# Eight-core transformer kernel: the second norm's root multiplied behind the up projections, a loaded centring matrix, and a new order on every engine

## The chip, the cores and the metric

The kernel runs on all eight cores of one Trainium2 chip. Each core has five engines that run their own instruction streams and wait for one another through semaphores: TensorE (PE in the profile, its weight loads PEld) for matmuls into PSUM, VectorE (DVE), ScalarE (ACT), GpSimd (POOL) and SyncE (SP), which here only issues DMAs. The metric is device time in microseconds of the slowest core, the median of several executions.

## The reference

Input x is 8 x 256 x 128 (batch, tokens, channels); each core computes one batch element. What is computed:

```python
xn = (x - mean) / sqrt(var + 1e-5)                      # over the 128 channels
y1 = attention(xn)            # 16 blocks of 16 tokens, one head, no scaling, biases
z = xn
for i in range(6):            # DEPTH
    # attn_layer: 16 heads of 64; q, k l2-normed per head, scaled, rotated;
    # local attention, windows of 32 tokens looking at their own and the previous one
    z = attn_layer(shift_tokens(z), Wqkv[i], q_scale[i], k_scale[i], Wo[i]) + z
    # ffn_layer: up to 2 x 341, value * gelu(gate), down to 128
    t = shift_tokens(z)
    mu = t.mean(-1); var = ((t - mu) ** 2).mean(-1)
    tn = (t - mu) / sqrt(var + 1e-5) * g[i] + bln[i]
    a, gate = split(tn @ W1[i] + b1[i])
    z = (a * gelu(gate)) @ W2[i] + b2[i] + z
out = x + y1 + z
```

`shift_tokens` takes the upper 64 channels from the token before. Everything is float32.

## The kernel before

**Layout.** Activations lie with channels on the 128 partitions and tokens along the free dimension. A *unit* u is one layer (u // 2) of one tile of 128 tokens (u % 2), so there are 12 units. The 16 heads of a unit are done in two *halves* h of 8 heads (512 columns). Names below carry (u, h).

**One unit.** `project(u, h, K|Q|V)` multiplies the tile by 512 columns of weights into one of two PSUM banks (keys use bank 0, queries bank 1, values bank h), and waits until that bank's previous content has been read. ScalarE squares keys and queries (`square`) and copies the raw queries (`copy_queries`); VectorE multiplies by the rotary cosines and, for keys, the sines (`rotate_cos`, `rotate_sin`), sums the squares per head (`sum_squares`) and takes the inverse root in eight small steps (`inverse_norms(u, h, steps)`); GpSimd multiplies the queries by the sines, adds, and multiplies by the inverse norm (`rotate_queries`, `add_keys`, `add_queries`, `norm_keys`, `norm_queries`). TensorE turns the results (`turn_keys`, `turn_queries`), ScalarE copies them out (`key_out`, `query_out`), TensorE writes the window's mask and adds the scores (`mask`, `score`: 32 small matmuls), VectorE takes the peak and subtracts it (`peaks`, `below_peak`), ScalarE takes the exponential (`numerators`), TensorE turns it, ScalarE copies it (`probs_out`), and TensorE mixes the values (`mix`). VectorE divides by the sum (`denominators`, `reciprocals`, `normalise`), TensorE turns (`turn_mixed`), ScalarE copies (`mixed_out`), TensorE projects out (`project_out`). The values go from PSUM to `vn` (`value_out`, ScalarE) and from there by eight or ten DMAs of SyncE into the windowed tile `v2`; `mix` waits for these.

**The second norm and the up projections.** `add_attention` adds the residual. `centre(u)` multiplies by I - 1/128 on TensorE, `square_centred` squares the result on ScalarE, `variance` averages it with a matmul, `variance_eps` adds epsilon on VectorE, `inverse_root` raises to -0.5 on GpSimd, `spread_root` spreads the row over all partitions with a matmul into the bank columns of the centred values. `scale_channels` has meanwhile multiplied the centred values by the channel gain into `xg`, and `normalise_channels` multiplies `xg` by the spread root into `xnT`, 128 columns plus one that holds the shift `ln_b`. `widen_gates` and `widen_values` multiply `xnT` by three parts of 114 rows of W1 each, into `stat_bank` and `ffn_bank`; in the first unit of a layer the extra column gives the shift's share, which `add_folded` adds to the bias. `gelu(u, f)` reads the gates from PSUM, `gated(u, f)` does (value + bias) * gate on VectorE, `narrow(u, f)` projects down, `add_ffn` adds the result to the stream. ScalarE changes its function table between Exp and Gelu twice a unit (`load_table`, line 625: a table load and one small activation).

**Order.** Every engine's order is written out by hand: a beginning, a loop `for s in range(2, 10)` (from 3 on ScalarE and VectorE) in which projections of unit s, the attention of unit s - 1 and the up and down projections of unit s - 2 are interleaved, and an end for units 9 to 11. Engines run in program order; a wait holds everything behind it on its engine.

**The start.** SyncE issues the loads of x, weights and rotary tables; ScalarE's queue that of the identity. VectorE clears half of `k2` and makes the centring matrix from the identity (line 1043, one `tensor_scalar`); GpSimd clears three window slots of `v2` and the other half of `k2`; ScalarE clears the other slots. `keep_busy(n, columns)` are matmuls whose result nobody reads.

## Time and profile before

| | |
|---|---|
| median of 3 runs | 278.33 us (278.15 to 278.49) |
| profiled execution | 278.99 us |
| span of its slowest core (6) | 276.8 us; all cores 272.2 to 276.8 |
| busy, core 6 | PE 254.3 (92%), PEld 173.1 (63%), DVE 218.3 (79%), ACT 194.0 (70%), POOL 163.9 (59%) |
| instructions | PE 2622, DVE 561, ACT 354, POOL 182 |
| chain that ended last | PE 42%, DVE 24%, issue 15%, ACT 12%, POOL 5% |
| DMA | 29.49 MB, mean 107 GB/s |

The span runs from a core's first to its last instruction; the execution's own time is 2.2 us longer. Busy times of matmuls are modelled and pipelined, so a busy TensorE is not one at its peak. The chain follows the work that ended last back through whatever released each step; "issue" is time in which the engine waited for nothing that the profile shows, which includes waits for DMAs whose landing it can't place.

### The profile page before, as it was taken

The page shows a single profiled execution, that of the slowest core. Times are in us where ns is not written, and L with a number is a line of the kernel's source. Part 1 is how long each engine was busy: PE and PEld are TensorE (multiplying, and loading weights), DVE is VectorE, ACT ScalarE, POOL GpSimd, SP SyncE. Part 2 cuts the span into 40 slices and gives each one's busy share as a digit, 9 for nine tenths or more (in the row PEclk, how much of TensorE's full clock was granted, in tenths as well). Part 3 has the DMA queues.
Part 4 walks back from the last instruction along what each step waited for, and adds up shares of the span by engine and source line. Part 5 has one row for each costly group of instructions (what it writes and reads, how often), then busy time and mean ns, then how long its engine had stood idle before and what let it go on. Part 6 is the DMA issues. An engine that isn't in the chain of part 4 may idle for free.

```text
span 276.0 us, 7570 instructions; the slowest of 8 cores (272.2 to 276.8 us)
## 1 busy us (share of the span) xinstructions
PE 254.3 (92%) x2622; PEld 173.1 (63%) x2622; DVE 218.3 (79%) x561; ACT 194.0 (70%) x354; POOL 163.9 (59%) x182
## 2 busy tenths in 40 slices
PE   6968799999999999999999999999999999899696
PEld 4644567576577576577577567567667657466474
DVE  5498887897897897897897897896897897885633
ACT  5667568769768768768768768768768758568541
POOL 7578747267467467468468368378377565547000
PEclk9999999999999999999999999999999999999999
DMA  6932562824732633734705725804725703301400
GB/s 148 280 130 50 121 179 69 188 74 95 169 81 64 163 107 84 182 81 113 193 28 120 144 84 124 191 16 106 173 69 129 200 3 82 74 0 42 99 11 10
DMA packets 17894, 29.49 MB, mean 107 GB/s; under 512 B 3008, under 2 KB 5184, under 8 KB 17856
## 3 DMA queue, kind: packets, MB, share of 16 engines
q1 hardware_dynamic: 17424, 28.85, 42.4%
q8 instruction: 21, 0.34, 0.5%
q10 hardware_dynamic: 432, 0.16, 0.2%
q14 instruction: 17, 0.14, 0.2%
HBM read 17.07 MB, written 0.13 MB: 62 GB/s over the span
## 4 chain that ended last, share of the span: by engine, by line
PE 42%; DVE 24%; issue 15%; ACT 12%; POOL 5%; DMA 1%; DVEq 1%; ACTq 0%; POOLq 0%
PE proj L1309 16%; PE turn L1295 9%; PE score L1356 5%; ACT sq L555 4%; DVE on L929 4%; ACT L625 3%; DVE rsin L879 3%; DVE rcos L870 2%; POOL qkr L438 2%; PE mix L1385 2%; DVE root_p L844 2%; DVE den L914 2%; PE stats L1429 2%; POOL rcos L431 2%; DVE root_h L846 1%
## 5 line engine op out<-in xcount | busy, mean ns | idle before, releaser
L1309 PE MATMUL proj<-wqkv,x_attn 128*128 128x512 f32 x144 | 77.8, 625 | 4.4 <-ACT sq L555 3.8
L431 POOL TENSOR_TENSOR rcos<-rcos,rsin 128x512 f32<-128x512 f32 x24 | 30.4, 1268 | 26.3 <-DVE rsin L879 22.6
L447 POOL TENSOR_TENSOR rsin<-q_raw,tables 128x512 f32<-128x512 f32 x24 | 30.5, 1270 | 22.5 <-ACT q_raw L562 22.5
L555 ACT ACTIVATE sq<-proj 128x512 f32<-128x512 f32 x48 | 28.6, 598 | 15.5 <-DVE rsin L879 6.5
L870 DVE TENSOR_TENSOR rcos<-proj,tables 128x512 f32<-128x512 f32 x48 | 32.8, 686 | 7.7 <-PE proj L1309 7.7
L454 POOL TENSOR_TENSOR rcos<-rcos,rsin 128x512 f32<-128x512 f32 x24 | 30.5, 1272 | 11.3 <-DVE root_h L840 9.7
L461 POOL TENSOR_TENSOR qkr<-rcos,rnorm 128x512 f32<-128x512 f32 x24 | 25.0, 1042 | 17.9 <-DVE rnorm L849 11.5
L585 ACT ACTIVATE k<-turn 64x512 f32<-64x512 f32 x48 | 28.3, 590 | 6.5 <-PE turn L1295 5.6
L1385 PEld LDWEIGHTS mix<-v,pT 128*32 128x32 f32 x768 | 19.8, 109 | 19.0 <-issue 11.2
L1295 PE MATMUL turn<-ident,qkr 128*128 128x128 f32 x192 | 30.0, 279 | 1.4 <-ACT k L585 0.5
L856 DVE TENSOR_REDUCE ssum<-sq 128x16 f32<-128x1024 f32 x24 | 29.2, 1218 | 2.6 <-issue 1.4
L625 ACT ACT_TABLE_LOAD x23 | 29.5, 1283 | 0.4
L1309 PEld LDWEIGHTS proj<-wqkv,x_attn 128*128 128x128 f32 x144 | 22.1, 192 | 12.1 <-issue 10.5
L1385 PE MATMUL mix<-v,pT 128*32 128x128 f32 x768 | 25.9, 275 | 3.5 <-issue 2.9
L438 POOL TENSOR_TENSOR qkr<-rcos,rnorm 128x512 f32<-128x512 f32 x24 | 25.1, 1045 | 4.3 <-DVE rnorm L849 3.6
L1356 PE MATMUL score<-k,qT 128*32 128x128 f32 x768 | 25.9, 275 | 1.3 <-ACT k L585 0.4
L1407 PE MATMUL ffn<-oT,wo 128*128 128x128 f32 x192 | 25.6, 283 | 1.4 <-ACT oT L614 1.4
L1295 PEld LDWEIGHTS turn<-ident,qkr 128*128 128x128 f32 x192 | 21.3, 141 | 7.5 <-POOL qkr L438 4.4
L1407 PEld LDWEIGHTS ffn<-oT,wo 128*128 128x128 f32 x192 | 23.2, 191 | 3.3 <-ACT oT L614 2.4
L1356 PEld LDWEIGHTS score<-k,qT 128*32 128x32 f32 x768 | 19.8, 109 | 6.2 <-issue 4.9
L605 ACT ACTIVATE pT<-turn 128x512 f32<-128x512 f32 x24 | 14.3, 597 | 10.4 <-PE turn L1295 9.7
L614 ACT ACTIVATE oT<-turn 128x512 f32<-128x512 f32 x24 | 14.3, 596 | 10.0 <-PE turn L1295 10.0
(116 smaller groups left out, 464.8 us busy)
## 6 DMA issues: line engine op xcount, KB each, us to landing
wqkv<-in_Wqkv_dram SPq DMA_DIRECT2D x36, 256.0 KB, 4.7
v<-vn SPq DMA_DIRECT2D x72, 128.0 KB, 2.4
wo<-in_Wo_dram SPq DMA_DIRECT2D x12, 256.0 KB, 5.3
v<-vn SPq DMA_DIRECT2D x36, 64.0 KB, 2.0
w<-in_W_dram SPq DMA_DIRECT2D x6, 342.0 KB, 5.5
w<-in_W_dram SPq DMA_DIRECT2D x6, 192.0 KB, 4.6
rotary<-in_rotary_dram SPq DMA_DIRECT2D x2, 160.0 KB, 7.3
rotary<-in_rotary_dram SPq DMA_DIRECT2D x2, 128.0 KB, 5.0
```

Of the source, the lines that this page charges most:

```text
L431: nc.gpsimd.tensor_tensor(rcos[:, h, K], rcos[:, h, K], rsin[:, h, K], ALU.add).then_inc(k_added[h], 1)
L438: nc.gpsimd.tensor_tensor(heads(qkr[:, h, K]), heads(rcos[:, h, K]), by_head(of_one(rnorm[:, h], K)), ALU.mult).then_inc(k_ready[h], 1)
L447: nc.gpsimd.tensor_tensor(halves(rsin[:, h, Q]), halves(q_raw[:, h])[:, :, ::-1, :], rotary_table(u, Q, 1), ALU.mult).then_inc(q_rotated_s ...
L454: nc.gpsimd.tensor_tensor(rcos[:, h, Q], rcos[:, h, Q], rsin[:, h, Q], ALU.add).then_inc(q_added[h], 1)
L555: nc.scalar.activation(sq[:, h, i], proj_bank[i][:, :], ACT.Square).then_inc(squared[i][h], 1)
L625: nc.scalar.activation(unused[:, column:column + 1], minus_half[:, 0:1], function).then_inc(table_loads, 1)
L870: nc.vector.tensor_tensor(halves(rcos[:, h, i]), halves(proj_bank[i][:, :]), rotary_table(u, i, 0), ALU.mult).then_inc(rotated_cos[i][h], 1)
L1295: return nc.tensor.transpose(out, in_, ident[:, :])
L1309: nc.tensor.matmul(proj_bank[h if i == V else i][:, :], x_attn[:, tokens(u)], wqkv[:, layer(u) % 2, h, i], start=True, stop=True).then_inc ...
L1356: last = nc.tensor.matmul(score_bank[rows, p * P:(p + 1) * P], qT[:, h, p, rows], window_keys(t, w, h, p), start=False, stop=True, skip_gr ...
L1385: last = nc.tensor.matmul(mix_bank[rows, p * P:(p + 1) * P], pT[:, h, p, rows], v2[:, t * TWIN + w, :, h, p * DIM_HEAD:(p + 1) * DIM_HEAD] ...
L1407: last = nc.tensor.matmul(ffn_bank[:, 0:P], wo[:, layer(u), h, p], oT[:, h, p], start=(h == 0 and p == 0), stop=(h == 1 and p == PAIRS - 1))
```

## The change

1. `scale_channels` writes `xnT` directly, and `normalise_channels` is gone: the up projections no longer wait for the root. The root is spread into `mix_bank`, copied to the SBUF tile `spread` by ScalarE (`spread_out`), and VectorE multiplies the projected gates (`scale_gates`, PSUM to SBUF) and values (`scale_values`, PSUM to PSUM) by it, 114 x 384 each. Gelu reads its input from SBUF. The variance goes to `mix_bank` too.
2. The centring matrix is an input, loaded on ScalarE's queue ahead of the identity. The windows and vectors are loaded on SyncE's queue. The memset of `k2`'s second half is split between GpSimd and VectorE. ScalarE clears one slot of `v2` ahead of the first squares instead of two. Key weights are loaded and used ahead of query weights. The first `keep_busy` is five matmuls of 128 columns instead of three of 256.
3. All four engines' orders are written anew. On TensorE the gates' projections stand ahead of the root's spread, values of half 1 are projected ahead of half 0 with the turn of keys before them, and the mask of the next unit moves behind the values' projections. On ScalarE the Gelu table load moves from ahead of `mixed_out` to ahead of `square_centred`, and `square(s, 0, K)` ahead of `probs_out(s - 1, 0)`. On GpSimd `norm_queries(s, 0)` and `inverse_root` move behind `add_queries(s, 1)`.

```diff
+            for i in (K, Q):
+                load_first(0, i)
+                sp.dma_start(rotary[:, i, 0:ANGLES + DIM_HEAD], rotary_d[:, i, 0:ANGLES + DIM_HEAD]).then_inc(loaded_rotary[i], 16)
+            load_first(1, K)
+            load_first(1, Q)
+            sp.dma_start(windows[:, :, :], windows_d).then_inc(loaded_windows, 16)
             sp.dma_start(wT[:, :, :], wqkvT_d).then_inc(loaded_first, 16)
+            sp.dma_start(vectors[:, :], vectors_d).then_inc(loaded_vectors, 16)
+            load_first(0, V)
+            load_first(1, V)
...
-            nc.gpsimd.memset(k2[:, 1], 0.0).then_inc(k2_zeroed[1], 1)
+            nc.gpsimd.memset(k2[:, 1, 1], 0.0).then_inc(k2_zeroed[1], 1)
...
             for s in range(2, 10):
+                norm_keys(s - 1, 1)
+                layer_tables(s - 1)
                 add_keys(s, 0)
                 rotate_queries(s, 0)
                 add_queries(s, 0)
-                norm_queries(s, 0)
                 norm_keys(s, 0)
                 rotate_queries(s, 1)
+                add_queries(s, 1)
+                norm_queries(s, 0)
                 inverse_root(s - 1)
-                add_queries(s, 1)
                 norm_queries(s, 1)
                 add_keys(s, 1)
-                norm_keys(s, 1)
-                layer_tables(s)
...
+            def spread_out(u):
+                if live(u):
+                    act.wait_ge(rstd_spread, u + 1)
+                    wait_unit_before(act, gates_scaled, u)
+                    wait_unit_before(act, values_scaled, u)
+                    nc.scalar.activation(spread[:, :], mix_bank[:, 0:P], COPY).then_inc(spread_ready, 1)
...
-                    act.wait_ge(gates_done, u + 1)
-                    wait_unit_before(act, h_ready, u * NF)
+                    act.wait_ge(gates_scaled, u + 1)
                     act.wait_ge(gate_bias_ready, layer(u) + 1)
-                    nc.scalar.activation(gate[0:PART, f], stat_bank[0:PART, f * (P + 1):f * (P + 1) + P], ACT.Gelu,
+                    nc.scalar.activation(gate[0:PART, f], gate[0:PART, f], ACT.Gelu,
...
+            act.dma_start(centring[:, :], centring_d).then_inc(loaded_centring, 16)
             act.dma_start(ident[:, :], identity_d).then_inc(loaded_ident, 16)
...
             for s in range(3, 10):
+                square(s - 1, 0, Q)
+                numerators(s - 2, 1)
+                copy_queries(s - 1, 0)
+                probs_out(s - 2, 1)
+                mixed_out(s - 2, 0)
+                copy_queries(s - 1, 1)
+                mixed_out(s - 2, 1)
+                square(s - 1, 1, Q)
+                square(s - 1, 1, K)
+                load_table(s - 2, ACT.Gelu)
                 square_centred(s - 2)
+                key_out(s - 1, 0)
                 value_out(s - 1, 0)
-                key_out(s - 1, 0)
                 value_out(s - 1, 1)
+                spread_out(s - 2)
                 query_out(s - 1, 0)
                 gelu(s - 2, 0)
                 gelu(s - 2, 1)
...
                 query_out(s - 1, 1)
                 numerators(s - 1, 0)
                 key_out(s - 1, 1)
+                square(s, 0, K)
                 probs_out(s - 1, 0)
-                square(s, 0, K)
-                square(s, 0, Q)
-                numerators(s - 1, 1)
-                copy_queries(s, 0)
-                probs_out(s - 1, 1)
-                load_table(s - 1, ACT.Gelu)
-                mixed_out(s - 1, 0)
-                copy_queries(s, 1)
-                mixed_out(s - 1, 1)
-                square(s, 1, Q)
-                square(s, 1, K)
...
-            load_table(9, ACT.Gelu)
             mixed_out(9, 0)
             copy_queries(10, 1)
+            mixed_out(9, 1)
             square(10, 1, Q)
-            mixed_out(9, 1)
             square(10, 1, K)
+            load_table(9, ACT.Gelu)
             square_centred(9)
+            value_out(10, 0)
             key_out(10, 0)
-            value_out(10, 1)
-            query_out(10, 0)
-            value_out(10, 0)
+            spread_out(9)
             gelu(9, 0)
             gelu(9, 1)
             gelu(9, 2)
+            query_out(10, 0)
+            value_out(10, 1)
...
-                    nc.vector.tensor_scalar(xg[:, :], stat_bank[:, STAT], vec("ln_g", layer(u)), None,
-                                            ALU.mult).then_inc(xg_ready, 1)
+                    nc.vector.tensor_scalar(xnT[:, layer(u), 0:P], stat_bank[:, STAT], vec("ln_g", layer(u)), None,
+                                            ALU.mult).then_inc(xnT_ready, 1)
...
-            def normalise_channels(u):
-                if live(u):
-                    dve.wait_ge(rstd_spread, u + 1)
-                    dve.wait_ge(xg_ready, u + 1)
-                    nc.vector.tensor_tensor(xnT[:, layer(u), 0:P], xg[:, :], stat_bank[:, STAT], ALU.mult).then_inc(xnT_ready, 1)
+            def by_part(bank, at):
+                return bank[0:PART, at:at + NF * (P + 1)].rearrange("p (f c) -> p f c", f=NF)[:, :, 0:P]
+            def spread_scale():
+                return spread[0:PART, :].rearrange("p (o c) -> p o c", o=1).broadcast_to([PART, NF, P])
+            def scale_gates(u):
+                if live(u):
+                    dve.wait_ge(gates_done, u + 1)
+                    dve.wait_ge(spread_ready, u + 1)
+                    wait_unit_before(dve, h_ready, u * NF)
+                    nc.vector.tensor_tensor(gate[0:PART], by_part(stat_bank, 0), spread_scale(), ALU.mult).then_inc(gates_scaled, 1)
+            def scale_values(u):
+                if live(u):
+                    dve.wait_ge(values_done, u + 1)
+                    dve.wait_ge(spread_ready, u + 1)
+                    nc.vector.tensor_tensor(by_part(ffn_bank, VALUES), by_part(ffn_bank, VALUES), spread_scale(),
+                                            ALU.mult).then_inc(values_scaled, 1)
...
-            dve.wait_ge(loaded_ident, 16)
-            nc.vector.tensor_scalar(centring[:, :], ident[:, :], -1.0 / DIM, None, ALU.add).then_inc(centring_ready, 1)
+            nc.vector.memset(k2[:, 1, 0], 0.0).then_inc(k2_zeroed[1], 1)
...
+            for s in range(2, 10):
+                scale_values(s - 2)
                 add_folded(s - 2, 0)
                 gated(s - 2, 0)
                 gated(s - 2, 1)
...
                 below_peak(s - 1, 0)
                 add_ffn(s - 2)
                 denominators(s - 1, 0)
+                reciprocals(s - 1, 0)
+                rotate_sin(s, 0)
                 rotate_cos(s, 0, K)
-                rotate_sin(s, 0)
                 peaks(s - 1, 1)
                 below_peak(s - 1, 1)
-                reciprocals(s - 1, 0)
                 sum_squares(s, 0)
                 normalise(s - 1, 0)
                 denominators(s - 1, 1)
-                inverse_norms(s, 0, (0,))
+                inverse_norms(s, 0, (0, 1))
                 reciprocals(s - 1, 1)
-                inverse_norms(s, 0, (1,))
+                inverse_norms(s, 0, (2,))
                 rotate_cos(s, 0, Q)
-                inverse_norms(s, 0, (2,))
+                inverse_norms(s, 0, (3,))
                 normalise(s - 1, 1)
                 rotate_cos(s, 1, K)
-                inverse_norms(s, 0, (3, 4, 5, 6, 7))
+                inverse_norms(s, 0, (4, 5, 6, 7))
                 rotate_sin(s, 1)
                 rotate_cos(s, 1, Q)
                 add_attention(s - 1)
                 sum_squares(s, 1)
-                inverse_norms(s, 1, (0, 1))
+                inverse_norms(s, 1, (0,))
+                scale_channels(s - 1)
                 variance_eps(s - 1)
-                inverse_norms(s, 1, (2,))
-                scale_channels(s - 1)
-                inverse_norms(s, 1, (3,))
-            normalise_channels(8)
-            inverse_norms(9, 1, (4, 5, 6, 7))
-            add_folded(8, 1)
+                inverse_norms(s, 1, (1, 2, 3, 4, 5, 6))
+                add_folded(s - 1, 1)
+                inverse_norms(s, 1, (7,))
+                scale_gates(s - 1)
...
-                    pe.wait_ge(xg_ready, u + 1)
-                    nc.tensor.matmul(stat_bank[:, STAT], rstd[:, :].broadcast_to([P, P]), ident[:, :],
+                    nc.tensor.matmul(mix_bank[:, 0:P], rstd[:, :].broadcast_to([P, P]), ident[:, :],
...
-            keep_busy(3, 2 * P)
+            keep_busy(5, P)
             pe.wait_ge(loaded_x, 16)
-            pe.wait_ge(centring_ready, 1)
+            pe.wait_ge(loaded_centring, 16)
...
             for s in range(2, 10):
-                project_out(s - 2, 1)
-                project(s - 1, 0, V, (s - 1, 1, K))
-                centre(s - 2)
-                turn_keys(s - 1, 0, (s - 2, 1, K))
-                variance(s - 2)
-                project(s - 1, 1, V, (s - 1, 1, Q))
-                spread_root(s - 2)
-                turn_queries(s - 1, 0, (s - 1, 0, K))
-                widen_gates(s - 2)
-                widen_values(s - 2)
-                score(s - 1, 0)
-                narrow(s - 2, 0)
-                turn_queries(s - 1, 1, (s - 1, 0, Q))
-                narrow(s - 2, 1)
-                narrow(s - 2, 2)
-                mask(s - 1, 1)
-                turn_keys(s - 1, 1, (s - 1, 1, Q))
                 project(s, 0, K, (s - 1, 0, V))
                 turn_probs(s - 1, 0, (s - 2, 1, MIXED))
                 score(s - 1, 1)
                 project(s, 0, Q, (s - 1, 1, V))
                 mix(s - 1, 0)
-                mask(s, 0)
                 turn_probs(s - 1, 1, (s - 1, 0, PROBS))
                 project(s, 1, K, (s, 0, K))
                 mix(s - 1, 1)
...
                 project(s, 1, Q, (s, 0, Q))
                 turn_mixed(s - 1, 1, (s - 1, 0, MIXED))
                 project_out(s - 1, 0)
...
+                project_out(s - 1, 1)
+                turn_keys(s, 0, (s - 1, 1, K))
+                project(s, 1, V, (s, 1, Q))
+                centre(s - 1)
+                project(s, 0, V, (s, 1, K))
+                variance(s - 1)
+                widen_gates(s - 1)
+                turn_queries(s, 0, (s, 0, K))
+                spread_root(s - 1)
+                widen_values(s - 1)
+                mask(s, 0)
+                score(s, 0)
+                narrow(s - 1, 0)
+                turn_queries(s, 1, (s, 0, Q))
+                narrow(s - 1, 1)
+                narrow(s - 1, 2)
+                mask(s, 1)
+                turn_keys(s, 1, (s, 1, Q))
...
             keep_busy(1, HALF, turn_bank[0])
+            widen_gates(11)
             spread_root(11)
             keep_busy(1, 2 * P, turn_bank[0])
```

## Rows read from the trace of the kernel before

**Rows 1.** Spans and mean granted TensorE clock of three of the eight cores.

```profile
core 0: 275.2 us, clock 1.000
...
core 6: 276.8 us, clock 1.000
core 7: 272.2 us, clock 1.000
```

**Rows 2.** Stretch; busy us of PE, PEld, DVE, ACT, POOL; clock, DMA, GB/s; core 6.

```profile
135.00:157.00 22.00, 21.43 (x248) 14.52 (x247) 18.38 (x48) 16.59 (x31) 13.57 (x15) 1.00 0.45 123
```

**Rows 3.** Timeline of the start, core 6: start, us, engine, instruction, idle before.

```profile
3.61 1.92 DVE L1043 TENSOR_SCALAR centring<-ident 128x128 f32<-128x128 f32 x1 [0.61 <-DMA ident<-in_identity_dram]
3.64 1.81 POOL L471 MEMSET k<- 128x2048 f32 x1
...
10.02 3.43 PE L1309 MATMUL proj<-wqkv,x_attn 128*128 128x512 f32 x4
```

**Rows 4.** The same of core 0.

```profile
3.40 0.38 DVE L1043 TENSOR_SCALAR centring<-ident 128x128 f32<-128x128 f32 x1 [0.40 <-DMA ident<-in_identity_dram]
...
8.28 3.78 PE L1309 MATMUL proj<-wqkv,x_attn 128*128 128x512 f32 x4
```

**Rows 5.** The same of core 7.

```profile
7.43 1.99 PE L1309 MATMUL proj<-wqkv,x_attn 128*128 128x512 f32 x4
```

**Rows 6.** Timeline of one period of the loop, core 6.

```profile
131.65 1.02 PE L1309 MATMUL proj<-wqkv,x_attn 128*128 128x512 f32 x2
...
143.23 1.10 PE L1309 MATMUL proj<-wqkv,x_attn 128*128 128x512 f32 x2 [0.20 <-ACT sq L555]
...
144.59 0.28 ACT L619 ACTIVATE windows<-stats 128x128 f32<-128x128 f32 x1 [1.50 <-PE stats L1416]
...
145.62 0.55 POOL L467 TENSOR_TENSOR rstd<-veps,minus_half 128x1 f32<-128x1 f32 x1 [0.53 <-DVE veps L951]
...
146.22 0.49 PE L1429 MATMUL stats<-ident,rstd 128*128 128x128 f32 x2
...
146.75 0.29 DVE L958 TENSOR_TENSOR xnT<-xg,stats 128x128 f32<-128x128 f32 x1 [0.78 <-PE stats L1429]
...
147.09 0.91 PE L1439 MATMUL stats<-xnT,w 128*114 128x128 f32 x6
...
148.04 0.89 ACT L633 ACTIVATE gate<-stats,b 114x128 f32<-114x128 f32 x3 [0.20 <-PE stats L1439]
...
148.59 1.08 PE L1356 MATMUL score<-k,qT 128*32 128x128 f32 x32
...
148.94 1.28 ACT L625 ACT_TABLE_LOAD   x1
...
150.24 0.20 ACT L625 ACTIVATE unused<-minus_half 128x1 f32<-128x1 f32 x1
...
151.21 0.39 PE L1343 MATMUL score<-windows,ident 128*128 128x512 bf16 x1 [0.24 <-ACT qT L594]
...
151.65 0.66 PE L1295 MATMUL turn<-ident,qkr 128*128 128x128 f32 x4
...
152.14 1.02 PE L1309 MATMUL proj<-wqkv,x_attn 128*128 128x512 f32 x2
```

**Rows 7.** Groups by line and shape: xcount, busy us, mean ns, idle before.

```profile
L454 POOL TENSOR_TENSOR rcos<-rcos,rsin 128x512 f32<-128x512 f32 x24 | 30.6, 1273 | 11.4 <-DVE root_h L840 9.7 <-DVE rcos L870 1.4
...
L438 POOL TENSOR_TENSOR qkr<-rcos,rnorm 128x512 f32<-128x512 f32 x24 | 25.1, 1046 | 4.3 <-DVE rnorm L849 3.6
...
L929 DVE TENSOR_TENSOR on<-mix,rden 128x512 f32<-128x512 f32 x24 | 16.4, 685 | 4.6 <-PE mix L1385 4.6
...
L1038 DVE TENSOR_TENSOR acc<-acc,ffn 128x256 f32<-128x256 f32 x1 | 0.4, 414 | 0.0
```

**Rows 8.** Timeline, core 6: the first value mix of unit 10.

```profile
239.91 1.08 PE L1385 MATMUL mix<-v,pT 128*32 128x128 f32 x32 [1.48 <-issue]
```

**Rows 9.** Timeline, core 6: the spread of the last unit's root.

```profile
270.50 0.49 PE L1429 MATMUL stats<-ident,rstd 128*128 128x128 f32 x2
```

More of the change, by code:

```diff
@@ L88, in shape_constants @@
     return {n: np.ascontiguousarray(a, dtype=f) for n, a in
-            {"windows": windows, "identity": np.eye(P)}.items()}
+            {"windows": windows, "identity": np.eye(P), "centring": np.eye(P) - 1.0 / DIM}.items()}
 def at_least(eng, sem, value):
@@ L169, in layers_kernel @@
         oT = sb("oT", [P, 2, PAIRS, P])
-        xg = sb("xg", [P, P])
+        spread = sb("spread", [P, P])
         unused = sb("unused", [P, 2 * UNITS])
@@ L476, in _ @@
                                         ALU.pow).then_inc(rstd0_ready, 1)
-            for i in (Q, K):
+            for i in (K, Q):
                 pool.wait_ge(loaded_rotary[i], 16)
@@ L704, in _ @@
             probs_out(0, 1)
+            copy_queries(1, 1)
+            mixed_out(0, 0)
             square(1, 1, Q)
-            mixed_out(0, 0)
-            copy_queries(1, 1)
+            square(1, 1, K)
             mixed_out(0, 1)
-            square(1, 1, K)
+            value_out(1, 0)
             load_table(0, ACT.Gelu)
@@ L748, in _ @@
                 key_out(s - 1, 1)
+                square(s, 0, K)
                 probs_out(s - 1, 0)
-                square(s, 0, K)
-                square(s, 0, Q)
-                numerators(s - 1, 1)
-                copy_queries(s, 0)
-                probs_out(s - 1, 1)
-                load_table(s - 1, ACT.Gelu)
-                mixed_out(s - 1, 0)
-                copy_queries(s, 1)
-                mixed_out(s - 1, 1)
-                square(s, 1, Q)
-                square(s, 1, K)
+            square(9, 0, Q)
+            numerators(8, 1)
+            copy_queries(9, 0)
+            probs_out(8, 1)
+            mixed_out(8, 0)
+            copy_queries(9, 1)
+            mixed_out(8, 1)
+            square(9, 1, Q)
+            square(9, 1, K)
+            load_table(8, ACT.Gelu)
             square_centred(8)
+            key_out(9, 0)
             value_out(9, 0)
-            key_out(9, 0)
             value_out(9, 1)
+            spread_out(8)
             query_out(9, 0)
@@ L797, in _ @@
             key_out(10, 1)
+            copy_queries(11, 0)
+            square(11, 0, Q)
             probs_out(10, 0)
             square(11, 0, K)
-            square(11, 0, Q)
-            copy_queries(11, 0)
             numerators(10, 1)
@@ L1143, in _ @@
-            scale_channels(1)
-            for s in range(3, 10):
-                normalise_channels(s - 2)
-                inverse_norms(s - 1, 1, (4, 5, 6, 7))
-                add_folded(s - 2, 1)
+            scale_gates(0)
+            inverse_norms(1, 1, (6, 7))
+            for s in range(2, 10):
+                scale_values(s - 2)
                 add_folded(s - 2, 0)
@@ L1421, in variance @@
                     pe.wait_ge(sqc_ready, u + 1)
-                    nc.tensor.matmul(ffn_bank[:, P:P + 2], sqc, mean[:, 0:2], start=True, stop=True).then_inc(var_done, 1)
+                    pe.wait_ge(normed[1], u + 1)
+                    nc.tensor.matmul(mix_bank[:, P:P + 2], sqc, mean[:, 0:2], start=True, stop=True).then_inc(var_done, 1)
             def spread_root(u):
@@ L1608, in _ @@
             project(10, 1, Q, (10, 0, Q))
-            mask(10, 0)
             turn_mixed(9, 1, (9, 0, MIXED))
```

324 lines of the change are left out of this document (146 added, 178 removed).

## The prediction

> **What bounds the kernel now.** I read the spans of the cores first [rows 1]: the time is that of the slowest core, 276.8 us of span in an execution of 278.99 us, so 2.2 us lie around the span; the median of the runs shown, 278.33, is 0.66 lower, and I sum against the median. Cores 0 and 7 do the same work in 275.2 and 272.2.
>
> The timelines of the start say why [rows 3, 4]. On core 6 VectorE starts the centring matrix at 3.61 and needs 1.92 us for an instruction that takes 0.38 on core 0. On core 6 a GpSimd memset of 1.81 us starts 0.03 later, and VectorE is done 0.08 after it; on core 0 it had finished before. The first projection starts at 10.02 there and at 8.28 on core 0: 1.74 apart, and the spans are 1.6 apart. Core 7 [rows 5] starts it at 7.43 and has four records in 1.99 us, where core 6 needs 3.43 and core 0 3.78: TensorE at its 2.4 GHz level there, at 1.2 GHz here, though the mean granted clock reads 1.000 for all three [rows 1].
>
> The middle is a loop whose periods are alike: from one projection of keys of half 0 (131.65) to the next (152.14) are 20.49 us, eight times [rows 6]. By the busy times of such a stretch [rows 2] TensorE has 21.43 of 22 us, VectorE 18.38, ScalarE 16.59, GpSimd 13.57. TensorE runs in program order, so what it waits for sets the period: the squared keys ahead of the first value projection (0.20 by the row, some 0.29 from start to start), the root's spread (about 0.20), the mask of half 1 (0.24 by the row; it needs the scores taken below their peak, which start when the scores of half 0 are done at 149.67), and the last turn of keys. The chain of waits goes around through these and is given to no one engine. So the question is what each edit does to these four places, counted from t = 0 at 131.65.
>
> **The start.** The centring matrix now comes by DMA, ahead of the identity, and VectorE's instruction is gone. The identity had landed by 3.40 on core 0 and 3.61 on core 6 (VectorE waited for nothing else), so the matrix should land then, and the input, with 64 KB more in front, a few tenths later than now. The bounds: nothing, if the input lands only when VectorE is done now (5.53), and 1.74 us, the whole lag of core 6 behind core 0. I take 1.5, near the upper end, since on core 0, where VectorE was done at 3.78, everything behind it came 1.74 earlier: the input was there. The Trainium skill, SBUF — State Buffer, section Who interferes with whom, says that VectorE's copy and tensor_scalar in two-port mode and GpSimd hold a shared pair of ports in turn and block each other fully. By it all of the excess, 1.92 less 0.38, is this lock, and the new half memset on VectorE meets none; the sum would be 1.54 instead of 1.5.
> The keys' projection ahead of the queries' lets VectorE begin one projection earlier, but the squares that release the second pair still follow the queries; the first value mix waits for value copies whose place in ScalarE's order is unchanged. I count that 0. The first units: ScalarE's Gelu there waited for the folded bias, which now lies ahead of scaling, and a value projection fills a wait before the second output projection. Laid out in order this gives 0.7 earlier at the loop's first projection; between 0 and 1, I take 0.5.
>
> **The loop, VectorE.** Removed: the product with the root, 0.29 and its wait of 0.78 [rows 6]. Added: two products of 114x384 from PSUM. No such instruction is in the trace; it lies between 128x256 (0.41) and 128x512 (0.685) [rows 7], so 0.55 by the line between them. The second also writes PSUM, which VectorE never does before; below by 0.41, above by 0.685, I take 0.55. Net +0.81 a unit, VectorE at 17.1 + 0.8 = 17.9 of 20.49: not the bound by itself.
>
> **The loop, TensorE up to the spread of the root.** Before it stand the same instructions as before, plus the gates' projections (two groups, 147.09 to 148.59, so 0.75 each) and the turn of queries (0.49, as from 151.65 to 152.14) [rows 6]. The mask moved from the first half was in a wait, its removal gives nothing. Swapping the values and turning the keys first hides the wait for squared keys (−0.29); the root is no longer waited for (−0.20) if GpSimd has it: it now comes behind a key norm, a rotation, an addition and a query norm (1.04, 1.27, 1.27, 1.04, then 0.55) [rows 6, 7], back to back from t = 10.2 to about 15.2. In the first half a root step moved ahead of the queries' cosine delays the second query projection by 0.10. The spread starts at 14.57 + 1.24 − 0.29 − 0.20 + 0.10 = 15.42, and GpSimd is ready 0.2 before it.
>
> **Behind the spread.** 0.53 until others see it (146.22 to 146.75), the ScalarE copy 0.28 as its 128x128 square [rows 6], and a handover of 0.06: VectorE scales the gates from 16.27 to 16.82, the three Gelus (0.89) run to 17.77, before 17.28: 0.49 later. The table load with its small activation (1.28 + 0.20) ends at 19.26, the copy of queries of half 1 (0.60) at 19.88, the turn of keys starts at about 19.98, the next projection at 20.47. Before they were 20.00 and 20.49. What ScalarE gave up is an idle stretch of some 0.5 behind its load. The other route: the copy of queries of half 0 goes behind the spread's copy and ends at 16.71, scores start at 16.84 (before 16.94), their peak is behind the last gated product on VectorE, which ends at 18.18, and so the mask is at 19.57 (before 19.56). Two routes close within 0.1 of the old period. **Eight periods: 0**, by bounds of 0.25 either way a period, 2 us in all: below, the three waits of 0.2 to 0.3 that the order could give back one of; above, VectorE's two products at 0.685 (0.27 more).
>
> The Gelu load goes from ScalarE's wait ahead of the mixed copies to right before the centred square. There ScalarE idled 1.50 us [rows 6] and the load and its activation take 1.48; hidden, with nothing to spare if the centring came earlier. The load begins 0.01 after the last Gelu ended and the small activation follows 0.02 after it [rows 6]. The Trainium skill, ScalarE: Activation LUTs, section What ACT_TABLE_LOAD costs, adds a drain of about 1.38 us, 2.66 in all for each switch. By the rows the move costs 0; by the rule it would put the centred square about 1 us later in every unit, a rival below.
>
> **The end.** The values of unit 10 are copied behind the Gelus, about 0.45 later; the mix that stood 1.48 us for their spreading over DMA [rows 8] stands longer (+0.45). Against that the keys of unit 11 are normed about a microsecond earlier, with VectorE's cosines and GpSimd's additions ahead of the norms: the last scores come 0.35 earlier, net −0.8 behind the mix. In the last unit the root's spread stands behind 0.97 us of dummy matmuls and the gates' projections, 0.75; it started at 270.50 [rows 9] and goes to 271.2 or so; scaling, Gelu and gating then follow one another, a third of a microsecond late in all (+0.35). Sum 0, by bounds of 1 either way.
>
> **Sum.** −1.5 − 0.5 + 0 + 0 = −2.0: 278.3 − 2.0 = 276.3 us. Own range of this case 275.0 to 277.6.
>
> **Rivals.** (A) The loop shortens. For it: TensorE is nearly full and loses two waits, and the gates' projections no longer hang on the root. Against: scores and Gelu come no earlier by the layout. 0.25 a period off: 276.3 − 2.0 = 274.3.
> (B) The loop lengthens, and the kernel is slower. One mechanism: the route spread, copy, scaling, Gelu, table load, queries of half 1, turn of keys has no slack left; whatever the two new handovers cost over 0.06, or the first product over 0.55, is paid in each of eight periods and the three units around them. Point of decision: 2.0 / 11 = 0.18 us a unit. At 0.35 a unit: 276.3 + 3.9 = 280.2. For it: VectorE must be free just at 16.27, between steps of the other norm's root. Against: it has idled there since those steps ended at about 15.9.
> (C) All cores start as core 7 did. The dummy matmuls are now five of 128 columns instead of three of 256, so the start is not that of now, and a single slow core decides. 272.2 + 2.2 less 0.66, less 0.5: 273.2.
> (D) The start gives nothing, since the input lands late: 277.8.
> (E) The load drains: about 1.0 a period more, 276.3 + 8 = 284. The rows speak plainly against it.
>
> **How the numbers follow.** Forecast 0.46, A 0.19, B 0.25, C 0.05, D 0.04, E 0.01. The forecast's terms alone leave 0.03 of its 0.46 near no change. About 0.2% (0.56 us) is what a measurement of this kernel can tell from no change: faster is under 277.8, slower over 278.9. Faster: 0.43 + 0.19 + 0.05 + 0.01 = 0.68; same: 0.03 + 0.03 + 0.03 of B = 0.09; slower: 0.22 of B and 0.01 of E = 0.23. The range leaves out C, E and the upper part of B: 273.8 to 279.4.
>
> **What would show it.** In the changed trace: the first centring at about 4 us on every core, no VectorE instruction of nearly 2 us, the first projection near 8.3 to 8.5 on the slowest core; the period between projections of keys of half 0 at 20.4 to 20.6; the root's spread at 15.4 after it; products of 0.55; ScalarE's Gelu ending at 17.8 and the centred square not late; the mix of unit 10 with a stall over 1.5; the last spread 0.7 later. I am wrong if the period moves by more than 0.2, most likely through the route in (B), or if slow cores still start their projections at 10.

## The result: 0.72% slower, and the profile after

The changed kernel takes 280.18 us (median of 7 runs, 279.09 to 282.38) against 278.49 for the kernel before: ratio 1.0072, 95% interval 1.0043 to 1.0102. The forecast was 276.3, on the other side. Executions in which cores ran slow over most of their length are left out of every figure here and below, and so are one of e2 (280.95 us) and one of e7 (280.84 us) that lie over 1.5% above the fastest of their kernel, which leaves two of e8, one each of e10 and e11, and four or more of all others.

First the spans and mean granted clocks of the changed kernel's cores, the view of [rows 1]; the execution took 280.15 us, 1.75 more than its longest span.

```profile
core 0: 278.4 us, clock 0.974
...
core 3: 272.1 us, clock 0.999
core 4: 272.6 us, clock 1.000
...
core 6: 273.5 us, clock 0.998
core 7: 277.8 us, clock 0.980
```

Six of eight cores end at 271.9 to 273.7, sooner than the slow cores before. Two do not, their mean clock is lower, and one core is enough to set the time. In the 7 runs 16 of 56 core values (one core's mean clock in one execution) are under 0.99, each run at least one; of the kernel before, 23 of 360 in the runs beside the experiments are, none under 0.988. The count sees only long or repeated losses: core 1 above (0.993, 273.5 us) had the half clock too, from about 252.5 to 256.

Core 0's start and one of its periods in the timeline, which answer to [rows 4] and [rows 6] (start us, us, engine, instruction, idle before):

```profile
3.70 0.77 PE L1515 MATMUL stats<-acc,centring 128*128 128x128 f32 x2 [0.31 <-DMA centring<-in_centring_dram]
...
8.11 3.64 PE L1317 MATMUL proj<-wqkv,x_attn 128*128 128x512 f32 x4 [0.29 <-DVE x_attn L1086]
...
128.25 1.04 PE L1317 MATMUL proj<-wqkv,x_attn 128*128 128x512 f32 x2
...
143.75 0.40 PE L1441 MATMUL mix<-ident,rstd 128*128 128x128 f32 x2
...
144.18 0.28 ACT L631 ACTIVATE spread<-mix 128x128 f32<-128x128 f32 x1 [0.30 <-PE mix L1441]
...
144.54 0.56 DVE L981 TENSOR_TENSOR gate<-stats,spread 114x384 f32<-114x384 f32 x1 [0.16 <-ACT spread L631]
...
145.14 0.99 ACT L643 ACTIVATE gate<-gate,b 114x128 f32<-114x128 f32 x3 [0.19 <-DVE gate L981]
146.14 1.28 ACT L637 ACT_TABLE_LOAD   x1
...
147.55 0.58 ACT L599 ACTIVATE qT<-turn 128x512 f32<-128x512 f32 x1
...
147.95 0.39 PE L1351 MATMUL score<-windows,ident 128*128 128x512 bf16 x1 [0.47 <-DVE probs L923]
148.27 0.63 PE L1303 MATMUL turn<-ident,qkr 128*128 128x128 f32 x4
148.73 1.02 PE L1317 MATMUL proj<-wqkv,x_attn 128*128 128x512 f32 x2
```

The start is 1.9 us earlier than in [rows 3] and the period is 20.48. The last keys projection of that kind, unit 10's, starts at 210.20 here, at 213.63 on core 6 before: 3.4 us ahead with about three quarters of the time gone. So more than everything is lost behind 210. The stretches of core 0 there, in the columns of [rows 2], show where (the clock stands third from the end):

```profile
221.00:233.00 12.00, 11.27 (x89) 7.63 (x89) 9.75 (x29) 10.01 (x20) 7.15 (x8) 1.00 0.23 54
233.00:236.00 3.00, 1.08 (x32) 0.81 (x32) 2.77 (x6) 2.01 (x4) 2.24 (x2) 1.00 0.50 117
236.00:238.00 2.00, 1.23 (x24) 1.26 (x28) 1.20 (x2) 0.63 (x1) 1.53 (x2) 0.69 0.15 35
238.00:240.00 2.00, 2.00 (x18) 0.98 (x10) 1.24 (x3) 0.00 (x0) 0.00 (x0) 0.50 0.00 0
...
255.00:257.00 2.00, 0.60 (x9) 0.34 (x13) 0.00 (x0) 1.94 (x5) 0.00 (x0) 1.00 0.64 149
257.00:264.00 7.00, 5.96 (x75) 4.43 (x68) 4.18 (x9) 2.01 (x4) 0.00 (x0) 0.52 0.01 2
264.00:270.00 6.00, 5.49 (x65) 4.53 (x65) 1.62 (x4) 1.20 (x2) 0.00 (x0) 0.99 0.04 11
```

Twice TensorE has little to do, 1.08 of 3 us and then 0.60 of 2; right behind each, the granted clock is at half, 1.2 GHz, for about 3 and 7 us, though TensorE is then busy nearly throughout. Below, such a stretch of 1.2 GHz is called a fall. The core's rows there, the first of which answers to [rows 8]:

```profile
236.77 1.93 PE L1396 MATMUL mix<-v,pT 128*32 128x128 f32 x32 [2.57 <-issue]
238.63 1.87 PE L1317 MATMUL proj<-wqkv,x_attn 128*128 128x512 f32 x2
...
254.17 0.63 PE L1303 MATMUL turn<-ident,qkr 128*128 128x128 f32 x4 [1.12 <-ACT qT L599]
255.03 0.39 PE L1351 MATMUL score<-windows,ident 128*128 128x512 bf16 x1 [0.23 <-DVE probs L923]
256.79 1.56 PE L1364 MATMUL score<-k,qT 128*32 128x128 f32 x32 [1.37 <-ACT k L590]
258.27 1.12 PE L1303 MATMUL turn<-ident,probs 128*128 128x128 f32 x4
260.08 1.93 PE L1396 MATMUL mix<-v,pT 128*32 128x128 f32 x32 [0.69 <-ACT pT L610]
```

Core 4 of the same execution keeps its clock. Its mix, and unit 11's second scores:

```profile
235.06 1.08 PE L1396 MATMUL mix<-v,pT 128*32 128x128 f32 x32 [1.06 <-ACT pT L610]
...
253.48 1.08 PE L1364 MATMUL score<-k,qT 128*32 128x128 f32 x32 [1.38 <-ACT k L590]
254.49 0.66 PE L1303 MATMUL turn<-ident,probs 128*128 128x128 f32 x4
```

And the place in unit 11 on core 6 of the kernel before:

```profile
257.03 0.39 PE L1343 MATMUL score<-windows,ident 128*128 128x512 bf16 x1 [0.95 <-DVE probs L908]
257.87 1.08 PE L1356 MATMUL score<-k,qT 128*32 128x128 f32 x32 [0.45 <-ACT k L585]
```

From the mix to unit 11's first value projection core 0 needs 7.95 us and core 4 6.35; from the second value projection to the last narrowing 28.39 and 26.04. The falls cost core 0 1.6 + 2.35 = 3.95 us. From unit 10's keys to the last narrowing it needs 5.45 us more than core 4; the other 1.50 is that its mix came 26.57 us behind those keys and core 4's 25.07, as the values landed later.

The explanations tested below: theory one, the clock falls behind TensorE's idle stretches in the new order of the last units; theory two, the scaling or the order of the last units costs the time by itself; theory three, the slow cores are those that start late.

### The profile page after: what moved, and what is told of

Same layout as the page of the kernel before. It is cut to its first block and busy times, and to the rows that moved or that the text cites. A ratio compares the mean times of both kernels' runs of the same rounds, so it can differ in the third digit from the quotient of the medians.

```text
span 278.4 us, 7616 instructions; the slowest of 8 cores (271.9 to 278.4 us)
## 1 busy us (share of the span) xinstructions
PE 249.6 (90%) x2611; PEld 175.7 (63%) x2626; DVE 228.9 (82%) x573; ACT 194.2 (70%) x366; POOL 162.9 (59%) x182
## 5 line engine op out<-in xcount | busy, mean ns | idle before, releaser
L1396 PEld LDWEIGHTS mix<-v,pT 128*32 128x32 f32 x768 | 21.0, 114 | 18.9 <-ACT pT L610 14.0
L1396 PE MATMUL mix<-v,pT 128*32 128x128 f32 x768 | 27.6, 287 | 3.5 <-issue 2.6
```

Of the source, the lines that this page charges most:

```text
L1396: last = nc.tensor.matmul(mix_bank[rows, p * P:(p + 1) * P], pT[:, h, p, rows], v2[:, t * TWIN + w, :, h, p * DIM_HEAD:(p + 1) * DIM_HEAD] ...
```

## The experiments

**e1, e2, e3: fill the idle stretches.** `keep_busy` issues matmuls on constants into a PSUM bank that is free there. e2 has the first edit, e3 the other two, e1 all three.

```diff
             score(10, 1)
+            pe.wait_ge(pT_ready[0], 11)
+            keep_busy(1, HALF)
+            keep_busy(1, 2 * P)
             mix(10, 0)
...
             score(11, 0)
+            keep_busy(1, HALF)
             turn_keys(11, 1, (11, 1, Q))
             mask(11, 1)
+            keep_busy(1, HALF)
             score(11, 1)
```

> The changed kernel with filler matmuls in its two long idle stretches of TensorE behind the loop: one of 128x512 and one of 128x256 ahead of the mix of unit 10 (2.57 us idle on core 0), one of 128x512 ahead of the turn of unit 11's second keys (1.12 idle) and one ahead of its second scores (1.37 idle). No wait is taken away. Theory one (the clock falls behind these stretches): the records at 1.2 GHz between 236 and 264 us vanish, every core ends at 271 to 275, and the time is 274 to 277, 1 to 2% under the kernel before. Theory two (the scaling itself or the order of the last units costs it): the time stays at 279 to 281. Theory three (the cores that are slow are those that start late): the time stays within 1 us of 280 and the slow cores are those with the last first projection.

> Only the filler ahead of the mix of unit 10. Theory one: the fall at 237 is gone, the one at 253 to 264 stays on some cores (it cost 2.35 us on core 0, the first 1.6): the slowest core ends near 276, the time is 277 to 279. If the first fall is what sets off the second one, 274 to 277 as with both. Theory two and three: 279 to 281.

> Only the fillers of unit 11. Theory one: the fall at 237 stays on some cores (1.6 us on core 0), the later one is gone: the slowest core ends near 275.5, the time is 276.5 to 278.5. Theory two and three: 279 to 281.

e1: 277.33 us, ratio to before 0.9947 (0.9932 to 0.9962), 2.85 us under the changed kernel, by work added and no wait removed. None of 48 core values has a clock under 0.99. Core 3, whose wait for the values is as long as core 0's was, keeps 2.4 GHz:

```profile
235.44 1.56 PE L1507 MATMUL turn<-mean 128*128 128x512 f32 x4 [0.37 <-ACT pT L610]
237.80 1.08 PE L1396 MATMUL mix<-v,pT 128*32 128x128 f32 x32 [0.80 <-issue]
```

e2: ratio 1.0002 (0.9977 to 1.0027), 17 of 88 core values under 0.99 (21 of 96 with the execution left out). e3: 0.9997 (0.9979 to 1.0014), 16 of 88. Each fill gives about half of the difference between the changed kernel and e1 back. In the profiled executions the falls of the last units come separately: e2 has them only behind 254 us (cores 3 and 6), e3 only between 235 and 243 (cores 0, 1, 5, 6 and 7). Theory one stands; theories two and three, which wanted 279 to 281 for all three, fall with e1. e1 came out a little above what theory one named (274 to 277): the first projections still ran at 1.2 GHz, wholly or in part, on seven of its eight cores, see e8.

**e4: the stretch opened in the kernel before, first attempt.**

```diff
             turn_queries(10, 1, (10, 0, Q))
...
+            project(11, 0, Q, (10, 1, V))
             turn_keys(10, 1, (10, 1, Q))
...
             score(10, 1)
-            project(11, 0, Q, (10, 1, V))
             mix(10, 0)
```

> The kernel before with one line moved: the projection of unit 11's first queries ahead of the turn of unit 10's second keys, so that it no longer lies in the wait of unit 10's mix; TensorE then idles 2.5 us there instead of 1.48. Same work, same wait. Theory one: on some cores the clock falls behind that stretch, with 1.5 us or more lost: ratio 1.003 to 1.01. Theory two and three: no change (within 0.2%).

Ratio 1.0006 (0.9994 to 1.0018), but the edit did not make what it was meant to:

```profile
231.73 1.12 PE L1309 MATMUL proj<-wqkv,x_attn 128*128 128x512 f32 x2 [0.81 <-DVE x_attn L996]
...
234.73 1.08 PE L1356 MATMUL score<-k,qT 128*32 128x128 f32 x32
235.63 1.06 PE L1385 MATMUL mix<-v,pT 128*32 128x128 f32 x32
```

The moved projection waits 0.81 us for its input, and the mix behind it none. There is no longer stretch, so this run says nothing for or against a fall.

**e12: the same, by exchanging two neighbours.**

```diff
             score(10, 1)
-            project(11, 0, Q, (10, 1, V))
             mix(10, 0)
+            project(11, 0, Q, (10, 1, V))
             project(11, 1, K, (11, 0, K))
```

> The kernel before with two neighbouring lines of TensorE exchanged: the mix of unit 10 ahead of the projection of unit 11's first queries, so that nothing lies in the wait of the mix and TensorE idles 2.5 us instead of 1.48. Nothing of the change is in it. Theory one: in a part of the cores the granted clock falls to 0.5 right behind that stretch, as in the changed kernel, and the time is 279.5 to 281.5 (1.0 for the projection that lies behind the mix now, and the rest for the clock). Rival (the fall belongs to the changed kernel's own load): no record below 1.00 behind the stretch, and 278.7 to 279.6.

Ratio 1.0098 (1.0071 to 1.0126), 281.3 us. Cores 0 and 2:

```profile
239.54 1.93 PE L1385 MATMUL mix<-v,pT 128*32 128x128 f32 x32 [2.63 <-issue]
241.40 3.78 PE L1309 MATMUL proj<-wqkv,x_attn 128*128 128x512 f32 x4
```

```profile
239.40 1.08 PE L1385 MATMUL mix<-v,pT 128*32 128x128 f32 x32 [2.14 <-issue]
240.41 1.98 PE L1309 MATMUL proj<-wqkv,x_attn 128*128 128x512 f32 x4
```

The old kernel's clock falls too, once TensorE idles 2.63 us on core 0 and 2.68 on core 4 (at half for 6.8 and 3.4 us); so the fall is no property of the scaling. The other six cores, with 1.83 to 2.46 us, kept theirs. But on cores that keep the clock the exchange alone costs 2.2 us (39.1 from the mix to the end of core 2, 36.9 on core 6 before), more than the 1.0 I had put on the projection, and the fall 2.0 more on core 0 (41.1). Most of this ratio is the order, not the clock.

**e7: short waits instead of fillers.** On VectorE the cosines of unit 10's second queries also go ahead of `sum_squares(10, 1)`, so that the value projection can follow.

```diff
             spread_root(9)
+            project(10, 1, V, (10, 1, Q))
             widen_values(9)
             turn_queries(10, 0, (10, 0, K))
-            project(10, 1, V, (10, 1, Q))
...
             spread_out(9)
+            value_out(10, 1)
             gelu(9, 0)
             gelu(9, 1)
             gelu(9, 2)
             query_out(10, 0)
-            value_out(10, 1)
...
+            query_out(11, 1)
             gelu(10, 0)
             gelu(10, 1)
             gelu(10, 2)
-            query_out(11, 1)
-            load_table(10, ACT.Exp)
             key_out(11, 1)
+            load_table(10, ACT.Exp)
```

> The changed kernel with another order in its last two whole units and no filler: the projection of unit 10's second values ahead of unit 9's up projection of the values and its copy ahead of unit 9's Gelus (so the spread of the values starts about 1.5 us sooner and the mix of unit 10 waits about 1.0 instead of 2.57), and in unit 11 the copy of the second queries ahead of the Gelus and that of the second keys ahead of the table load. Theory one (the clock falls behind the long idle stretches): with the stretches short, the granted clock stays at 1.00 on nearly all cores and the time is 275 to 277.5, without a single filler. If only fillers help, or the scaling costs it: 278.5 to 281.

277.1 us, ratio 0.9936 (0.9917 to 0.9955); 3 of 40 core values are under 0.99 (5 of 48 with the execution left out). Core 0:

```profile
234.62 1.08 PE L1396 MATMUL mix<-v,pT 128*32 128x128 f32 x32 [0.38 <-ACT pT L610]
...
251.63 0.39 PE L1351 MATMUL score<-windows,ident 128*128 128x512 bf16 x1 [1.39 <-DVE probs L923]
...
253.58 1.07 PE L1303 MATMUL turn<-ident,probs 128*128 128x128 f32 x4 [0.54 <-ACT probs L604]
```

The mix no longer waits for the values at all. Unit 11 keeps one stretch of 1.39 us ahead of the mask, and this core falls there (a turn takes 1.07 instead of 0.66). Since the waits themselves are shorter here, the time doesn't tell how much of the gain is the clock.

**e5: the start alone, in the kernel before.**

```diff
+            act.dma_start(centring[:, :], centring_d).then_inc(loaded_centring, 16)
             act.dma_start(ident[:, :], identity_d).then_inc(loaded_ident, 16)
...
-            dve.wait_ge(loaded_ident, 16)
-            nc.vector.tensor_scalar(centring[:, :], ident[:, :], -1.0 / DIM, None, ALU.add).then_inc(centring_ready, 1)
...
-            pe.wait_ge(centring_ready, 1)
+            pe.wait_ge(loaded_centring, 16)
```

> The kernel before with the centring matrix loaded by a DMA of the ScalarE queue ahead of the identity's, and VectorE's operation that made it taken out; nothing else of the change. My forecast's first term: the cores that lost 1.5 to 1.9 us between 3.4 and 5.5 us on that operation (3 of 8 or more) start their first projection at 8.3 instead of 10.0, and the time falls by 1.5: 276 to 277.5, ratio 0.992 to 0.997. Rival (the start is taken up later, or the new transfer is late by as much): 278 to 278.8.

277.25 us, ratio 0.9941 (0.9928 to 0.9953): −1.5 us. Every core starts its first projection at 7.85 to 8.37, none at 10.

**e8: the start at 2.4 GHz.** e1 with one edit more:

```diff
-            keep_busy(5, P)
+            keep_busy(7, P)
```

> The kernel with both stretches of the tail filled (277.33 us), and with 7 instead of 5 filler matmuls ahead of the first centring, so that TensorE has no idle stretch of 0.3 to 0.8 us while it waits for the centring matrix. If that stretch is what sets most cores to 1.2 GHz in their first projections (four of them take 3.63 us there and 1.98 on the cores that start at 2.4 GHz), they start at 2.4 GHz and the time is 275 to 276.5; if it is not, 277.3 to 277.6 (the fillers end 0.2 us behind the matrix at most).

275.8 us (two executions), ratio 0.989 (0.9873 to 0.9907), 1.5 under e1. All eight cores have 3.74 us from the first to the second pair of projections, which one of e1's had (the others 4.5 to 5.5). The number of dummies is not all that decides: with five, 2 of 8 cores of the changed kernel and 5 of 8 of e7 had 3.74 too, and with seven, 6 of 8 of e9. Core 3:

```profile
3.61 0.63 PE L1507 MATMUL turn<-mean 128*128 128x128 f32 x2
4.38 0.77 PE L1515 MATMUL stats<-acc,centring 128*128 128x128 f32 x2
...
8.31 1.98 PE L1317 MATMUL proj<-wqkv,x_attn 128*128 128x512 f32 x4
```

There is a third place that no experiment filled, 1.57 us at about 20 us, which the kernel before does not have there. On cores 0, 4 and 7 of e8 the clock falls behind it for 3.4 us, as on core 0:

```profile
20.91 0.66 PE L1303 MATMUL turn<-ident,qkr 128*128 128x128 f32 x4 [1.57 <-POOL qkr L466]
21.41 1.51 PE L1317 MATMUL proj<-wqkv,x_attn 128*128 128x512 f32 x2
```

**e11: the same in the kernel before**, e5 with `keep_busy(7, P)` for `keep_busy(3, 2 * P)`.

> The kernel before with the centring matrix from a DMA (277.25 us by itself) and 7 fillers of 128x128 instead of 3 of 128x256 ahead of the first centring. If the start at 2.4 GHz is worth what it was in the changed kernel with both stretches filled (277.33 to about 275.7), the time is 275.5 to 276.3, and the scaling behind the up projections is needed for none of the gain. If it gives nothing here: 277 to 277.5.

One execution is left: 276.27 us, no interval. It lies at the upper end of what I named, and suggests, without showing it, that most of the gain is to be had without the scaling.

**e6, e10: the product of the gates made twice, and cut to a third.** e6 writes the added one to scratch; e10 scales only the first of three parts for units 1 to 8 and leaves out the other two, so it computes something else.

```diff
+                    if 0 < u < 9:
+                        nc.vector.tensor_tensor(again[0:PART], by_part(stat_bank, 0), spread_scale(), ALU.mult)
                     wait_unit_before(dve, h_ready, u * NF)
```

```diff
-                    nc.vector.tensor_tensor(gate[0:PART], by_part(stat_bank, 0), spread_scale(), ALU.mult).then_inc(gates_scaled, 1)
+                    n = 1 if 0 < u < 9 else NF
+                    nc.vector.tensor_tensor(gate[0:PART, 0:n], by_part(stat_bank, 0)[:, 0:n], spread_scale()[:, 0:n], ALU.mult).then_inc(gates_scaled, 1)
```

> The changed kernel with the product of the gates made twice for units 1 to 8, the added one (114x384, into bf16 scratch that nobody reads) ahead of the real one. My forecast's loop term says 0 because a product of 0.56 us lies inside the cover of the keys' turn (0.72 us left between the end of the table load and that turn): the period stays at 20.49 us and the time within 0.3 us of the changed kernel's 280.2. Rival (the scaling stands on the path of every unit): the period grows by 0.4 to 0.56 us and the time by 3 to 4.5.

> The changed kernel with the product of the gates cut to the first of its three parts for units 1 to 8 (the other two keep what was there, so the computation is another one). Doubling that product lengthened the period by 0.48 us, so it stands on the path of each unit. If it is the only thing that does, cutting it by about 0.25 us shortens the period to 20.25 and the time by 2; if another path (the turn of the keys, the table load) stands right behind it, the period stays between 20.40 and 20.49 and the time within 0.7 of the changed kernel's.

e6: 284.5 us, ratio 1.018 (1.0148 to 1.0212). A keys projection to the next, e6 core 0:

```profile
128.21 1.04 PE L1320 MATMUL proj<-wqkv,x_attn 128*128 128x512 f32 x2
...
149.18 1.02 PE L1320 MATMUL proj<-wqkv,x_attn 128*128 128x512 f32 x2
```

20.97 us: 0.48 of the added 0.56 comes through in every unit. e10, core 4:

```profile
125.75 1.09 PE L1318 MATMUL proj<-wqkv,x_attn 128*128 128x512 f32 x2
...
142.04 0.29 DVE L982 TENSOR_TENSOR gate<-stats,spread 114x128 f32<-114x128 f32 x1 [0.16 <-ACT spread L631]
...
145.97 1.02 PE L1318 MATMUL proj<-wqkv,x_attn 128*128 128x512 f32 x2
```

The product takes 0.29 instead of 0.56 and the period is 20.22, 0.27 shorter; the one execution left took 274.9 us, 5.3 under the changed kernel, of which the eight periods are 2.2; one execution can't place the rest. The loop hangs on this product, and nothing else stands within 0.27 us behind it. The expectation of e6 missed: it gave the route through the table load to the keys' turn a slack of 0.72. Between the two stands the copy of the second queries, 0.58 us, which ends at 148.13 in the period shown, 0.14 ahead of the turn (0.15 in e6). The prediction's own layout had that copy, and a second route without slack, through the peaks to the mask; TensorE's 0.47 us wait for `probs` ahead of the mask is that one. Both hang on the product, and which of the two ends last is not shown.

**e9: both remedies.** e7, `keep_busy(7, P)` at the start, and:

```diff
+            keep_busy(1, HALF)
             mask(11, 1)
             score(11, 1)
```

> The changed kernel with the new order of the last two whole units (277.14 us by itself), 7 filler matmuls at the start, and one filler of 128x512 ahead of the last mask, where core 0 of the reordered kernel idled 1.39 us and then fell to 1.2 GHz. Theory one: every core ends at 270 to 273.5 with a granted clock of 0.99 or more, and the time is 274.5 to 275.8: faster than the kernel before, than the changed one, and than either with one of the two remedies. If a filler in the way costs what the clock gives back: 276 to 277.

275.65 us (275.4 to 275.88), ratio 0.9887 (0.9863 to 0.9911): 1.1% under the kernel before and, by the two ratios, 1.8% under the changed one. Spans of the profiled execution are 271.2 to 274.1, a little above what I named at the top, and 2 of 32 core values are at 0.988, where I had named 0.99 or more for every core. It beats both kernels; that it beats e8 is within their intervals.

## Why the prediction was wrong

**The failed step** is the sum of the end: "Sum 0, by bounds of 1 either way". From the keys projection of unit 10 to the last narrowing the slowest core needed 59.84 us before (213.63 to 273.47, core 6) and 64.76 after (210.20 to 274.96, core 0): +4.9 where 0 stood. Core 4, whose clock did not fall, needed 59.31: −0.5, inside the bounds, though by terms that missed and cancelled (last paragraph below). What broke the bounds is the clock, which was in no term.

**How it came about.** I had the value copy 0.45 later (it shows 0.44: the spreading starts 18.08 after the keys projection, 17.64 before) and wrote that the mix's stall grows by that. But the stall is what TensorE waits, not when the values land. The diff also moves unit 11's query projection, about 1 us of work, out of that place. 1.48 became 2.57 on core 0. In unit 11 ScalarE waits 1.30 us for the scaled gates ahead of the Gelus, and the copy of the second queries stands behind them, so there the 0.95 and 0.45 of before became 1.12, 0.23 and 1.37. e1 gave 2.85 us back by filling the places and shortening no wait; that shows the cause.

The mean clock near 1.000 of [rows 1] had hidden what the 1.99 against 3.43 us of [rows 3, 5] did show, and what I used for the start only: the same four records can run at 2.4 or at 1.2 GHz, and which it is differs between cores. The Trainium skill, TensorE: Matmul & The Clock Gate, section HAM oscillation — how this bites in real kernels, describes the case: TensorE waits for a transfer, its clock is throttled, and the next piece starts cold. The trace agrees on cores 0 and 7, with the mix at 1.93 us instead of 1.08. Core 6 of the same execution waited 2.57 too and had its mix in 1.08, so length alone does not decide.

**The start: right.** −1.5 alone (e5); in the changed kernel the first centring starts at 3.56 to 3.91 on all cores. The rule on the port shared by VectorE and GpSimd (the Trainium skill, SBUF — State Buffer, section Who interferes with whom) had given 1.54; e5, which replaced only that instruction by a load, agrees.

**The first units: too small.** From the first projection to the loop's first keys core 0 needs 38.25 us and core 6 before 39.64: −1.4 where −0.5 stood, outside its bounds of 0 and 1. Start and first units together gave more than the 2.0 of the forecast on the core that ended last, 3.4; the latest core of e1 reached unit 10's keys at 211.06, 2.6 ahead.

**The loop: 0, right, and its working nearly held.** The spread starts at 15.50 (forecast 15.42). GpSimd's root ends at 15.35, not 0.2 ahead of 15.42: the five steps named for it add up to 15.37, not to the 15.2 given. The product starts at 16.29 (16.27, though its terms add up to 16.29) for 0.56 (0.55), the Gelus end at 17.88 (17.77), the keys' turn starts at 20.02 (19.98), the period is 20.48 to 20.49 (20.47). Rival B named the right fragility, no slack (e6), but not its price here. Its 280.2 is the time measured, by another mechanism, so it was not right either. Rival A did not come: TensorE's busy time fell from 21.43 of 22 [rows 2] to 19.19 of 20.48, but the product of the gates holds the period (e10). Rival C's condition, a start at 2.4 GHz on all cores, came only with e8. Of D and E nothing was seen: the load starts 0.01 after the last Gelu, 1.28 us each, and the period did not grow.

**The end on a core that kept its clock.** The mix of unit 10 came 25.07 us after the keys projection on core 4 (26.28 before, core 6): 1.2 sooner, where 0.45 later stood, since the values landed sooner there. Behind the mix the second scores of unit 11 came after 18.42 instead of 17.96 us: the 0.8 that I gave to the earlier keys did not show. That the sum came within its bounds on this core is luck. The last spread came after 31.63 instead of 30.59: +1.0, of which I had 0.7.

## What to carry to other kernels

When an edit moves an instruction out of a wait, the wait keeps its end and the engine's idle stretch grows by that instruction; for TensorE, count the idle stretches of the new order, not only the ends of its waits, and look at the single instruction's duration behind each, since the mean clock hardly shows one fall (0.993 on core 1). With eight cores and the slowest as the measure, falls that take one core in four, as here (16 of 56), set nearly every run. Shorten the stretch by order first, then fill what is left with dummy matmuls that write where nobody reads.

## What the runs showed of the hardware

Stretches of 2.1 to 2.8 us without a matmul, and pairs of 1.1 and 1.4 us with little between, were followed by 1.2 GHz on some cores and not on others of the same program; what tells them apart is left open. The stretches of 1.19 to 1.60 us ahead of the mix, on all eight cores before, were followed by none, but that is no safe length: the 1.57 us at about 20 us were followed by a fall on 6 of 72 cores, in the profiled executions of the nine kernels with the changed kernel's beginning (the changed kernel, e1 to e3 and e6 to e10). A fall lasted about 3 us on core 0 the first time and 7 the second, the second with waits in between.
